# An AdaLN block with a gated recurrence and eight experts: the first batch's tokens chosen within the recurrence

## The edit

Batch 0 is chosen alone, in stages 9 to 16 of the recurrence with four rounds a stage; its ties, selection and numbering follow in stage 16. Its lists for the first two units are made, and their rows fetched, within the first block. Batches 1 to 3 are chosen together in units 0 to 5 (3, 6, 6, 5, 5 and 5 rounds). The order of units becomes eight experts of batch 0, then the other three batches, expert by expert; the weights come in 15 loads. ScalarE makes the high parts of the weights and normalises the fetched rows (GpSimd stores the negated product of mean and reciprocal deviation for that), VectorE makes the low parts. The buffers in DRAM become one for each batch instead of one for each pair.

```diff
-        PB = B // 2
+        CHOSEN = ((0,), (1, 2, 3))
+        NB = [len(c_) for c_ in CHOSEN]
+        PB = max(NB)
...
             def compare(self, n):
-                dve = self.dve
-                for b in range(PB):
-                    ins = dve.tensor_scalar(hit[:, b, :], probsT[:, b, :], cand_f[:, b:b + 1], None, ALU.is_ge,
-                                            ALU.add, accum_out=n_hit[:, b:b + 1])
+                dve, v = self.dve, self.v
+                for b in range(v.nb):
+                    ins = dve.tensor_scalar(v.hit[:, b, :], v.probsT[:, b, :], v.cand_f[:, b:b + 1], None, ALU.is_ge,
+                                            ALU.add, accum_out=v.n_hit[:, b:b + 1])
                 ins.then_inc(q_cnt[self.p], 1)
...
-        LOADS = (0, 1, 2, 3, 0, 1, 4, 5, 6, 7)
-        UNITS = ([(0, 0), (0, 1), (1, 0), (1, 1)] + [(n, b) for half in ((0, 1), (2, 3)) for n in (2, 3) for b in half]
-                 + [(4, 2), (4, 3), (5, 2), (5, 3)] + [(n, b) for n in (6, 7) for b in range(B)]
-                 + [(n, b) for half in ((0, 1), (2, 3)) for n in (8, 9) for b in half])
-        SPLIT_IN = {1: (0, 0, 1, 1), 2: (2, 2, 3, 3), 3: (4, 4, 5, 5), 4: (10, 10, 11, 11), 5: (12, 12, 13, 13),
-                    6: (14, 14, 15, 15), 7: (16, 17, 18, 19), 8: (20, 21, 22, 23), 9: (24, 24, 25, 25)}
+        LOADS = tuple(range(E)) + tuple(range(E - 1))
+        LATER = CHOSEN[1]
+        UNITS = ([(n, 0) for n in range(E)] + [(n, b) for n in range(E - 1, NL - 2) for b in LATER]
+                 + [(n, b) for half in ((1,), (2, 3)) for n in (NL - 2, NL - 1) for b in half])
+        SPLIT_IN = [(None, None, 0, 0)] + [(LAST_OF[n - 2] + 1 if n > 1 else 0,) * 2 + (LAST_OF[n - 2] + 2 if n > 1 else 1,) * 2
+                                           for n in range(1, NL)]
...
-        PAIR_AT, ROUNDS_IN = 2 * GB + 4, 3
+        PAIR_AT, ROUNDS_IN = GB + 4, 4
...
@@ GpSimd, first block
                     pool.tensor_tensor(x1[g % 2][:, :, D + 1], ve2[:], mhalf[:], ALU.pow).then_inc(r_rs2, 1)
+                    pool.wait_ge(r_rs2, 2 * g + 2)
+                    pool.tensor_tensor(ve2[:], x1[g % 2][:, :, D], x1[g % 2][:, :, D + 1], ALU.mult).then_inc(r_nm2, 1)
+                    pool.wait_ge(r_nm2, 2 * g + 1)
+                    pool.tensor_scalar(x1[g % 2][:, :, D], ve2[:], -1.0, None, ALU.mult).then_inc(r_nm2, 1)
...
+                    if s == NG + 2:
+                        fetch(pool, 0)
+                fetch(pool, 1)
...
@@ VectorE, first block: a stage, and behind the last one
+                    bits(None, n[0])
                     if r_ is not None:
                         scan(r_)
+                    bits(n[0], n[1])
                     if d is not None:
                         residual(d)
-                    bits(None, n[0])
+                    bits(n[1], n[2])
+                    if s == NG:
+                        chosen.ties()
                     if a is not None:
                         stats1(a)
                     clip(c_)
                     if s == PAIR_AT:
                         chosen.share()
-                    bits(n[0], n[1])
+                    bits(n[2], n[3])
+                    if s == NG:
+                        chosen.select()
...
-                    bits(n[1], n[2])
+                    bits(n[3], None)
+                    if s == NG:
+                        chosen.number()
                     if e_ is not None:
                         keep_scores(e_)
-                    bits(n[2], None)
                 gated_u(NG - 1)
                 scan(NG - 1)
-                bits(None, DRAIN)
+                chosen.keep_slots()
                 residual(NG - 2)
-                bits(DRAIN, DRAIN + 1)
+                list_first(dve, 0)
                 keep_scores(NG - 3)
                 residual(NG - 1)
-                bits(DRAIN + 1, DRAIN + 2)
-                bits(DRAIN + 2, DRAIN + 3)
+                list_first(dve, 1)
                 keep_scores(NG - 2)
-                bits(DRAIN + 3, DRAIN + 4)
-                bits(DRAIN + 4, DRAIN + 5)
                 keep_scores(NG - 1)
-                for n in range(DRAIN + 6, BITS):
-                    bits(n - 1, n)
-                bits(BITS - 1, None)
-                chosen.ties()
-                chosen.select()
-                chosen.number()
-                chosen.keep_slots()
...
@@ the second block
-        CHOSEN_IN = FIRST_OF[2] + 4 - LISTED
-        PER_STEP = 6
+        CHOSEN_IN = E - LISTED
+        PER_UNIT = [3, 6, 6, 5, 5, 5]
...
@@ ScalarE, second block
+                def split_hi(n, q):
+                    raw, parts, at = quarter_of(n % 2, q)
+                    if n >= 1:
+                        act.wait_ge(f_w1 if q < 2 else f_w2, 16 * n)
...
+                    act.activation(parts[0][:, at, :], raw[:, at, :], ACT.Copy).then_inc(f_wh, 1)
+                def normalise(u):
+                    act.wait_ge(f_in[u % 2], 16 * CT * (u // 2 + 1))
+                    x_u = rows_in[u % 2]
+                    for t in range(CT):
+                        ins = act.activation(x_u[:, t, 0:D], x_u[:, t, 0:D], ACT.Identity, bias=x_u[:, t, D:D + 1],
+                                             scale=x_u[:, t, D + 1:D + 2])
+                    ins.then_inc(f_n, 1)
+                normalise(0)
+                for q in range(2):
+                    split_hi(0, q)
                 exp_scores(act, 1)
...
                 for u in range(NU):
                     turned_rows(u)
+                    work = splits_in(u)
+                    for n, q in work[:4 if u else 2]:
+                        split_hi(n, q)
                     if u >= 1:
                         weigh(u - 1)
+                        if u + 1 < NU:
+                            normalise(u + 1)
                     for m in range(KH):
+                        if u == 0 and m == 3:
+                            normalise(1)
...
@@ VectorE, second block: a unit
                     bits(n[1], n[2])
                     if late:
                         chosen.number()
-                    if u == 0:
-                        for q in range(2, 4):
-                            first_chunk(q)
-                    if work:
-                        split_chunk(*work[0])
+                    for w in work[:2]:
+                        split_lo(*w)
                     bits(n[2], n[3])
-                    if u + 1 < NU:
-                        normalise(u + 1)
+                    if u:
+                        for w in work[2:3]:
+                            split_lo(*w)
                     for m in range(KH):
                         lo(u, m)
...
-                        if m == 6 and len(work) > 1:
-                            split_chunk(*work[1])
+                        if m == 6:
+                            for w in work[3:] if u else work[2:]:
+                                split_lo(*w)
```

More of the change, by code:

```diff
@@ L158, in adaln_kernel @@
[L158 to L170, removed]
+        ZEROS = 8
+        ZERO = TOK * D // P // ZEROS
+        class Views:
+            def __init__(self, p):
+                nb = NB[p]
+                np_, base = nb * P, (ZERO, 0)[p]
+                v = [scratch[:, base + n * np_:base + (n + 1) * np_] for n in range(10)]
+                self.nb, self.np = nb, np_
+                self.shifted, self.expd, self.probs = v[0:3]
+                self.probsT, self.gt, self.eq, self.ceq, self.sel, self.csel, self.slot1 = \
+                    [w.rearrange("p (b t) -> p b t", b=nb) for w in v[3:10]]
+                self.gt_, self.sel_ = v[4], v[7]
+                self.slot_i, self.slot_lo, self.slot_hi = [v[n].bitcast(I32) for n in (0, 1, 6)]
+                self.top, self.total, self.inv = [t[:, 0:nb * ST] for t in (top, total, inv)]
+                self.hit = hit[:, 0:nb, :]
+                self.cand, self.kept, self.flip, self.n_hit, self.n_eq, self.n_sel, self.need, self.room, self.first_slot = \
+                    [t[:, 0:nb] for t in (cand, kept, flip, n_hit, n_eq, n_sel, need, room, first_slot)]
+                self.cand_f = self.cand.bitcast(F32)
+                self.counts, self.hits, self.ties, self.firsts = [psR[:, np_ + j * nb:np_ + (j + 1) * nb] for j in range(4)]
+                self.turned = psR[:, 0:np_]
@@ new lines, in adaln_kernel @@
+        views = [Views(p) for p in range(2)]
+        q_step = [sem(f"choice{p}_vector_steps") for p in range(2)]
+        q_exp = [sem(f"choice{p}_exp") for p in range(2)]
+        q_pT = [sem(f"choice{p}_probsT_in_psum") for p in range(2)]
+        q_cnt = [sem(f"choice{p}_hits_counted") for p in range(2)]
+        q_num = [sem(f"choice{p}_hits_summed") for p in range(2)]
+        q_bit = [sem(f"choice{p}_candidate_steps") for p in range(2)]
+        q_off = [sem(f"choice{p}_offsets_in_psum") for p in range(2)]
@@ L171, in adaln_kernel @@
+        q_slot = [sem(f"choice{p}_slots_turned") for p in range(2)]
```

(119 more changed lines are left out.)

362 lines of the change are left out of this document (141 added, 221 removed).

## The program it belongs to

```python
x = x + ga * recurrence(layernorm(x) * (1 + ca) + sa)      # a scan over 2048 tokens, six 256x256 products
h = layernorm(x) * (1 + cb) + sb
probs = softmax(h @ gate_w)                                # 8 experts
g, m = top_k(transpose(probs), k=512)                      # per batch and expert: weights and tokens
y = gelu(h[m] @ w1) @ w2                                   # 256 -> 1024 -> 256 for each expert
x = x + gb * bfloat16(scatter_add(m, g * y))
```

## The kernel as it stood

| what | value |
|---|---|
| device time, median of 3 runs | 1176.59 us (1173.68 to 1178.0) |
| profiled execution: its own time | 1172.04 us |
| profiled execution: span | 1170.2 us |
| mean granted TensorE clock | 0.951 |
| busy, share of the span | PE 91%, PEld 80%, DVE 67%, ACT 56%, POOL 35% |

### Profiler output for the unedited kernel

One profiled execution on the slowest core, in us unless ns is written; L12 is line 12 of the kernel. 1 busy time (PEld: TensorE's weight loads), 2 busy tenths in 40 slices (PEclk: granted clock), 3 DMA queues, 4 the chain that ended last, 5 costly groups with the idle time before them and its releaser, 6 DMA issues.

```text
span 1170.2 us, 18640 instructions
## 1 busy us (share of the span) xinstructions
PE 1062.7 (91%) x6986; PEld 941.2 (80%) x6986; DVE 788.5 (67%) x1855; ACT 653.5 (56%) x1009; POOL 415.1 (35%) x352
## 2 busy tenths in 40 slices
PE   6579999989941799999999999999999999999994
PEld 5467888878830698888988998899889988998884
DVE  3658888879866688887545675656555656556667
ACT  2337666666501555665556655665566556656772
POOL 1012111111003144444444544444444444534452
PEclk8779999999965799999999999999999999999998
DMA  6004533232014344433232444443433243547982
GB/s 221 0 1 144 182 125 126 73 60 55 19 37 55 100 90 81 82 83 79 45 48 42 98 104 83 82 92 74 82 47 90 40 82 47 142 113 230 288 294 90
DMA packets 81849, 111.95 MB, mean 96 GB/s; under 512 B 16864, under 2 KB 68704, under 8 KB 80736
## 3 DMA queue, kind: packets, MB, share of 16 engines
q1 hardware_dynamic: 54864, 73.48, 19.6%
q0 software_dynamic: 24576, 36.37, 18.1%
q10 hardware_dynamic: 2320, 0.93, 0.3%
HBM read 68.48 MB, written 42.27 MB: 95 GB/s over the span
## 4 chain that ended last, share of the span: by engine, by line
PE 59%; DVE 5%; issue 1%; ACT 1%; POOL 1%; DMA 1%; POOLq 0%; ACTq 0%; DVEq 0%
PE psum L1743 29%; PE psum L1768 27%; PE psum L1710 2%; DVE w_raw L1558 1%; DVE hidT L1613 1%; PE psum L1719 1%; DVE scratch L1562 1%; DMA rows_in<-x_rows,idx_cur 1%; POOL rows_in L1382 0%; DVE place L1542 0%; POOL out_x L1423 0%; ACT acc L1476 0%; ACT hf L1490 0%; DVE res_t L1562 0%; ACT xf L1447 0%
## 5 line engine op out<-in xcount | busy, mean ns | idle before, releaser
L1768 PE MATMUL psum<-xT,w 128*128 128x512 f32 x1536 | 369.9, 397 | 3.9 <-DVE xT L1591 3.9
L1743 PE MATMUL psum<-w,hidT 128*128 128x256 f32 x3072 | 367.2, 280 | 6.3 <-DVE hidT L1613 6.3
L1743 PEld LDWEIGHTS psum<-w,hidT 128*128 128x128 f32 x3072 | 358.7, 188 | 8.8 <-DVE hidT L1613 7.9
L1768 PEld LDWEIGHTS psum<-xT,w 128*128 128x128 f32 x1536 | 284.9, 189 | 62.7 <-DVE xT L1591 4.3
L1613 DVE TENSOR_TENSOR hidT<-hf,hidT 128x512 fp32r<-128x512 f32 x256 | 175.6, 691 | 224.8 <-ACT hidT L1494 224.8
L1395 POOL DMA_INDIRECT ffn_rows<-rows_y,idx_cur x120 | 194.0, 1617 | 226.9 <-issue 153.4
L1382 POOL DMA_INDIRECT rows_in<-x_rows,idx_cur x128 | 146.1, 1142 | 215.7 <-DVE idx_cur L1553 181.3
L1465 ACT ACTIVATE rows_y<-psum,g_cur 128x256 f32<-128x256 f32 x128 | 53.9, 470 | 241.6 <-PE psum L1743 238.9
L1490 ACT ACTIVATE hf<-psum 128x512 f32<-128x512 f32 x256 | 152.7, 597 | 61.4 <-PE psum L1768 43.2
L1494 ACT ACTIVATE hidT<-hf 128x512 fp32r<-128x512 f32 x256 | 161.8, 632 | 8.2
L557 POOL TENSOR_SCALAR ve<-x 128x4 f32<-128x4 f32 x16 | 3.7, 229 | 215.0 <-DVE x L693 215.0
(11 more groups left out here) (202 smaller groups left out, 1225.4 us busy)
## 6 DMA issues: line engine op xcount, KB each, us to landing
w_raw<-in_L_ffn_w SPq DMA_DIRECT2D x20, 1024.0 KB, 5.8
x_rows<-x SPq DMA_DIRECT2D x16, 516.0 KB, 3.9
x_buf<-in_L_attn_x SPq DMA_DIRECT2D x16, 512.0 KB, 5.7
ffn_rows<-scratch SPq DMA_DIRECT2D x8, 1024.0 KB, 7.6
w_raw<-ffn_rows SPq DMA_DIRECT2D x16, 512.0 KB, 8.0
scratch<-x_rows SPq DMA_DIRECT2D x12, 512.0 KB, 7.3
out_x<-scratch SPq DMA_DIRECT2D x12, 512.0 KB, 3.8
rows_in<-x_rows,idx_cur POOLq DMA_INDIRECT x136, 3.0
```

The costliest lines, as they stand in the source:

```text
L1743: ins = pe.matmul(y_tile(u, t), hidT[qs][:, k, t * P:(t + 1) * P], w2_s[n % 2][qm][:, k, :], start=(x_ == 0), stop=(x_ == len(terms) - 1))
L1768: ins = pe.matmul(H_bank[m % 4], w1_s[n % 2][qs][:, k, m * P:(m + 1) * P], xT[qm][:, k, :], start=(x_ == 0), stop=(x_ == len(terms) - 1))
```

## On the chip

The kernel needs nearly the same time, 0.36% less.

| what | before | after |
|---|---|---|
| device time, median of 20 runs | 1172.98 us (1171.83 to 1178.42) | 1169.68 us (1166.43 to 1174.93) |
| ratio after / before, 95% interval | | 0.9964 (0.9952 to 0.9975) |
| profiled execution: its own time | 1172.04 us | 1173.53 us |
| profiled execution: span | 1170.2 us | 1171.7 us |
| mean granted TensorE clock | 0.951 | 0.951 |

The change saves 3.3 us of the medians (0.28%; 0.36% by the ratio), where 13 us were forecast. The forecast was taken from 1176.59 us, the median of the three runs known then. The profiled execution of the changed kernel is one of its longer ones: its 20 executions run from 1166.43 us at a mean clock of 0.957 to 1174.93 us at 0.951. So the traces are compared place by place, and where the clock adds to a place, that is said.

A forecast was written before the change was run, and what follows sets the result against it. The prediction held TensorE full in the second half and nearly still only in the hand-over, with added work on VectorE. Sum: 26 - 8 - 5 = 13 us gained, 1163 us, between 1147 and 1181 us.

The forecast's parts named there:

- The hand-over: Between the blocks: with the pair's threshold search taken out, the first product starts at 363 us, 26 us earlier.
- The recurrence: First block: eight stages with rounds instead of four, 1 us for each of four more; 8 us with the last stage's work.
- its other 4 us, for the last stage: Last stage of the recurrence: ties and numbering there add 4 us.
- Units 0 to 6: Start of the second block: three-batch compares and more splits add about 2 us VectorE work a unit, partly hidden; 5 us in all.
- The feared way to slower: First seven units: TensorE's counts wait for three-batch compares, 4 us more each, about 1187 us; slower by over 0.5%: chance 0.14.
- Later units and the end stay: Second block after the first seven units, and the program's end: no change in time.

## Review

### Why the prediction was right about the hand-over and wrong about the time

The main cause of the small gain: the hand-over between the blocks became 32.6 us shorter, and in the profiled executions (1171.7 against 1170.2 us) all of it was given back: 10.8 us by the last stage of the recurrence, 12.5 us in units 0 to 7, 7.4 us in the last three units, and 3.2 us in GpSimd's drain behind the last store. Medians give 1169.68 against 1172.98 us, ratio 0.9964 (0.9952 to 0.9975); the profiled execution of the changed kernel, at 1173.53 us, is 3.9 us above its median. Against the forecast sum of 13 us gained (26 us at the hand-over, less 8 us in the recurrence and 5 us in units 0 to 6), the traces show 3.8 us more up to the first unit, and then 7.5 us less in units 0 to 7, 7.4 us less in the last three units and 3.2 us less at the end.

**The hand-over (forecast 26 us, less 4 us for the ties and the numbering in the recurrence's last stage): 32.6 us, right in kind and under-sized.** The prediction said that only there TensorE stands nearly still, and that taking the search out moves the first unit forward. From the start of stage 16, the recurrence's last in the loop, to the first unit's turning are 54.6 us instead of 87.1, and that stage holds the new ties and selection. With the fetches put back into the second block the same stretch is 55.1 us, so it is not the early fetch: in the changed kernel ScalarE's first work of the second block starts at 359.42 us, right behind GpSimd's closing drain of the first (to 359.16 us), which ends 2.2 us behind the last of eight indirect DMA issues. How the 32.6 us divide between search, ties and lists was not measured.

**The recurrence (forecast 4 us for four more stages): 10.8 us, a mis-sized term.** The prediction took 1 us for each of four more stages with rounds; its other 4 us, for the last stage, lie in the stretch above. The stages with four rounds of one batch are 1.5 to 2.2 us longer than a plain one of 15.8 us, seven of them, where before three were 1.1 us longer. So a round of one batch costs a stage 0.4 to 0.5 us, no less than a round of two (1.1 us for three). The rounds make 8.8 us of the 10.8; 1.0 us is in the stage just ahead of the first round (21.99 against 20.96 us), and 1.0 us stood ahead of the search already. No run varied the rounds. Hand-over and recurrence together brought the first unit 21.75 us forward, where 26 less 8 were forecast: up to here the forecast was 3.8 us too low.

**Units 0 to 6 (forecast 5 us): 12.5 us with unit 7, a mis-sized term, and not where it was put.** The prediction spread about 2 us more of VectorE's work over every unit with rounds. From 440 to 480 us VectorE is busy 32.83 us instead of 32.13, and units 2 to 5, with five or six rounds of three batches, take as long as before (24.04 to 24.37 us against 24.35 to 24.37). What grew are the ends of the search: units 0 and 1, where everything starts at once, by 7.8 us, and units 6 and 7, with the ties, by 5.1 us. The feared way to slower, TensorE's counts waiting for comparisons in each of the first units, came in unit 0 alone, where the first count waited 2.11 us. In unit 1 TensorE waited 2.42 us for a low part, and behind that 27 matmuls took 4.97 us where 24 take 3.07 us at the full clock. With VectorE's splits moved behind that low part, this wait was replaced by one of 2.1 us for the next comparison. In units 6 and 7 the waits for ties and lists are 2.9 us longer than before; the other 2.2 us lie behind them, where the granted clock fell (0.51 from 540 to 542 us). Moving a split of 1.2 us there left the longest wait at 2.0 us. Up to 2.5 us of the 12.5 differ between executions of the same units, and no run shows what would win them back.

**"Later units and the end stay": this step failed.** It left out that the normalising went to ScalarE, in the last units too, where ScalarE also rounds the sums and its work stands at the head of the chain. With 2.08 us of normalising ahead of the first gelu, the rounding started 1.04 us later, and TensorE waited 2.3 to 2.4 us for VectorE instead of 1.2 to 1.6. Behind the longer waits its granted clock fell, and 78 matmuls took 11 us instead of 9.4. With the last three units' rows normalised on VectorE again the changed kernel took 1166.11 us, ratio 0.9914 (0.989 to 0.9938); with the same move to ScalarE made in the kernel before, that took 1179.84 us, ratio 1.0048 (1.003 to 1.0066). (That kernel stores the mean where the new bias would stand, so those rows hold other values there; the work is the same.) By the ratios that is 5.9 us and 5.6 us (of 1173) for one cause, in opposite directions, the second without any other part of the change. The prediction put ScalarE's new work at nothing and gave no reason; what counted was which chain stood behind that work in these units.

The traces agree: behind the wait of 2.36 us at 1091 us the granted clock is 0.50 from 1092 to 1094 us and 1.00 again from 1096 us on, and a wait of 2.18 us that several executions share is followed by a fall in one and not in another, as shown below.

**The end of the program.** 3.2 us were outside anything the prediction looked at: GpSimd's closing drain, a record of the trace that the views count as no work, takes 7.24 us in the changed kernel and 3.99 us in the kernel before. In both it starts 0.6 us behind the end of the last DMA packet, so it is not the wait for the stores. Halving the number of buffers in DRAM did not shorten it (7.24 us). Its cause is open.

### What to carry to other kernels

Work that is moved to a less busy engine is priced in each stage where it lands, by what waits behind it there: here the same move cost nothing that shows in the middle of the kernel (493.5 us from unit 8 to unit 29 against 493.4 before) and 5 to 6 us in the last three units, where another chain begins on that engine. A hole that is closed earlier shows its next limit at once, so a forecast for it needs the engine's whole order up to the next wait, and not the sum of what was taken out. Where TensorE pauses anyway, one microsecond more cost 2.3 to 2.5 us of a unit here, clock included; look at the granted clock in the stretch behind each wait.

### What the runs showed of the hardware

Waits of nearly the same length did or did not lower TensorE's clock. Behind the recurrence's last stage, the projection of the last group follows a wait of 2.18 us. The 6 us around it (columns as above: PE, PEld, DVE, ACT, POOL, granted clock, DMA) and TensorE's timeline behind it, each time first of the changed kernel, then of the run that differs from it only in the order of unit 0, which comes later:

```profile
330.00:336.00 6.00, 3.92 (x11) 3.29 (x11) 5.76 (x17) 0.00 (x0) 1.88 (x4) 0.53 0.00 0
```

```profile
330.00:336.00 6.00, 4.82 (x28) 4.38 (x29) 5.66 (x14) 0.00 (x0) 2.68 (x4) 1.00 0.00 0
```

```profile
332.08 0.55 PE L1213 MATMUL psum<-bias_rows,pick 128*128 128x256 f32 x1 [2.18 <-DVE x L894]
332.44 1.91 PE L1215 MATMUL psum<-Wout,hs 128*128 128x256 f32 x4
```

```profile
331.18 0.36 PE L1213 MATMUL psum<-bias_rows,pick 128*128 128x256 f32 x1 [2.18 <-DVE x L894]
331.37 1.03 PE L1215 MATMUL psum<-Wout,hs 128*128 128x256 f32 x4
```

Four matmuls take 1.91 us in one and 1.03 us in the other, and unit 0 starts 52.11 us behind stage 16 instead of 54.58. In the second block, the waits of 1.2 to 1.6 us that are told here were followed by no fall. The wait of 2.0 us for the lists' places in unit 6 was followed by one in each of the six profiled kernels that have it; in the changed kernel:

```profile
537.56 0.35 PE L420 MATMUL psum<-vals_u,place 128*128 128x8 bf16 x8 [1.98 <-DVE place L402]
```

```profile
540.00:542.00 2.00, 2.00 (x12) 2.00 (x11) 0.75 (x2) 1.45 (x3) 1.70 (x2) 0.51 0.33 39
```

The waits of 2.02 and 2.12 us in unit 1 of two variants were followed by none, and of those of 2.3 to 2.4 us most were followed by one. So the length of a wait alone did not decide it. The 20 executions of the changed kernel run from 1166.43 us at a mean granted clock of 0.957 to 1174.93 us at 0.951.
